# Shorter chains in the layer norms, key copies split over two DMA queues, and matmuls that nobody reads in the last waits, in an eight-core fp32 transformer layer

### Which function is being tuned?

```python
x = x + layernorm(attention1(layernorm(x)))   # x: (8, 1024, 128), 8 heads of 64, rope, causal
x = x + layernorm(ffn(layernorm(x)))          # two residual steps, four layer norms

def ffn(x):                                   # attention again: 8 heads of 16, not causal
    for e in range(4):                        # 256 rows of the sequence each
        xn = layernorm(x[e]) * w + b
        m = 128 // 2**e                       # 128, 64, 32, 16 input columns
        q, k, v = (xn[..., :m] @ W[:, :m].T + bias for W, bias in (q_, k_, v_))
    a = softmax(q @ k.T * scale) @ v
    return [pad(a[e][..., :m] @ o_w[:m, :m] + o_b[:m]) + x[e] for e in range(4)]
```

### What was edited?

In the norms, GpSimd no longer negates the mean: VectorE does it after its statistics, while GpSimd computes the variance term and the power; the output projection's norm and the last norm of half 1 use the mean and the reciprocal deviation directly, with no shift. The last norm of half 1 leaves ScalarE and GpSimd: VectorE subtracts the mean, waits for the power, and multiplies and adds the residual in one operation for each tile. For the keys of half 1, SyncE issues the copies of two heads of each group and ScalarE's queue those of the other two. Fourteen matmuls of 128x512, whose results nothing reads, come after the last `oev`, the last `o2T` and the last `aoT` (3, 8 and 3). The weights of the scheduler and its constants are new too, so the order of the items and their banks differ in the whole kernel.

```diff
+def shifted(n, c):
+
+    return n != "proj" and (n, c) != ("f", 1)
+
+
 def norm_of(n, c):
+    if (n, c) == ("f", 1):
+        return [("stats", n, c)]
     return [("stats", n, c), ("norm", n, c)] + ([] if n == "proj" else [("normp", n, c)])
 
 
 def normed(n, c):
+    if (n, c) == ("f", 1):
+        return [(("stats", n, c), "G")]
     return [(("norm", n, c), "V")] if n == "proj" else [(("norm", n, c), "A"), (("normp", n, c), "G")]
 
 
@@ -177,10 +186,16 @@
 HALVES = [i for c in range(2) for i in take_in(c) + values(c) + between(c) + project2(c) + finish(c)]
 
...
+IDLE = [
+    [("oev", 1, 1, 1), "A", 3], [("o2T", 1, 1, 1), "P", 8], [("aoT", 1), "P", 3],
+]
+FILLS = [("fill", k, j) for k, (_, _, count) in enumerate(IDLE) for j in range(count)]
+ALL += FILLS
...
+            if old[1:3] == (1, "k") and old[0] == "proj2":
+                out["A"].append((("issue", old[3]), "A"))
...
+        out["pow_done"] = 1 + (item[1] == "y") + 1 + shifted(*item[1:])
...
+SLACK, RESERVED, STAY = 0.47, 0, 580.6
...
+        def copy_rows(queue, item, heads):
+
+            _, c, w, g = item
+            src = hilo[:, SLOT_AT[item] % 2].bitcast(F32)
+            dst = (qs if w == "q" else ks)[c].bitcast(F32)
+            for h in heads:
+                rows = slice(2 * D2 * h, 2 * D2 * h + 2 * D2)
+                for k in range(2):
+                    part = 1 if w == "q" else k
+                    queue.dma_start(dst[2 * D2 * k:2 * D2 * k + 2 * D2, 4 * g + h, :], src[rows, part, :])\
+                        .then_inc(stacked2[c, w, g], 16)
...
+                copy_rows(sp, item, range(2 if (c, w) == (1, "k") else 4))
...
+                if k == "fill":
+                    before_it, engine, _ = IDLE[item[1]]
+                    if engine == "V":
+                        pe.wait_ge(vec_done, after("vec_done", before_it))
+                    elif engine == "A":
+                        pe.wait_ge(evac_done, after("evac_done", before_it))
+                    elif engine == "G":
+                        pe.wait_ge(pow_done, after("pow_done", before_it))
+                    mm(m[:, :], identr, y0t[:, half(0)], start=True, stop=True)
+                    return
...
+                elif item[0] == "issue":
+                    part = ("proj2", 1, "k", item[1])
+                    act.wait_ge(vec_done, after("vec_done", part))
+                    act.wait_ge(cleared, after("cleared", ("clear", "k", 1)))
+                    copy_rows(act, part, range(2, 4))
...
             def power(item):
                 _, n, c = item
-                pool.wait_ge(vec_done, after("vec_done", item))
+                if shifted(n, c):
+                    pool.wait_ge(link, after("link", item))
+                else:
+                    pool.wait_ge(vec_done, after("vec_done", item))
                 which, ts = slice(int(n != "y"), 2), tiles(c)
                 forms = [(0, 1.0, EPS), (1, 1.0 + EPS, EPS * EPS)] if n == "y" else [(1, 1.0, EPS)]
                 for k, times, plus in forms:
                     nc.gpsimd.tensor_scalar(var[:, k, ts], moments[:, ts, 1], times, plus, ALU.mult, ALU.add)\
                         .then_inc(pow_done, 1)
-                nc.gpsimd.tensor_scalar(lowmean[:, ts], moments[:, ts, 0], -1.0, 0.0, ALU.mult, ALU.add)\
-                    .then_inc(pow_done, 1)
-                pool.wait_ge(pow_done, after("pow_done", item) - 2)
+                pool.wait_ge(pow_done, after("pow_done", item) - 1 - shifted(n, c))
                 add(rstd[:, which, ts], var[:, which, ts], neghalf[:, which, ts], ALU.pow).then_inc(pow_done, 1)
-                pool.wait_ge(pow_done, after("pow_done", item) - 1)
-                m = lowmean[:, ts].unsqueeze(1)
-                add(shift[:, which, ts], rstd[:, which, ts], m.to_broadcast([P, 2, HT]) if n == "y" else m, ALU.mult)\
-                    .then_inc(pow_done, 1)
+                if shifted(n, c):
+                    pool.wait_ge(pow_done, after("pow_done", item) - 1)
+                    pool.wait_ge(vec_done, after("vec_done", item))
+                    m = lowmean[:, ts].unsqueeze(1)
+                    add(shift[:, which, ts], rstd[:, which, ts], m.to_broadcast([P, 2, HT]) if n == "y" else m, ALU.mult)\
+                        .then_inc(pow_done, 1)
 
             def normp(item):
                 _, n, c = item
...
                     last = V.bn_aggr(moments[:, t, :], st[:, t, :])
+                if shifted(n, c):
+                    last.then_inc(link, 1)
+                    ch.wait()
+                    last = V.tensor_scalar(lowmean[:, tiles(c)], moments[:, tiles(c), 0], -1.0, None, ALU.mult)
...
-                        last = V.tensor_scalar(dst(t), src(t), rstd[:, 1, t:t + 1], shift[:, 1, t:t + 1], ALU.mult, ALU.add)
+                        last = V.tensor_scalar(dst(t), src(t), moments[:, t, 0:1], rstd[:, 1, t:t + 1],
+                                               ALU.subtract, ALU.mult)
...
-                if k == "add":
+                if item == ("add", 1):
+                    for t in range(HT, NT):
+                        last = V.tensor_scalar(ya[:, t, :], ya[:, t, :], moments[:, t, 0:1], None, ALU.subtract)
+                    last.then_inc(link, 1)
+                    ch.wait()
+                    dve.wait_ge(pow_done, after("pow_done", ("stats", "f", 1)))
+                    for t in range(HT, NT):
+                        last = V.scalar_tensor_tensor(x1[:, t, :], ya[:, t, :], rstd[:, 1, t:t + 1], x1[:, t, :],
+                                                      ALU.mult, ALU.add)
+                elif k == "add":
                     dve.wait_ge(evac_done, after("evac_done", ("norm", "f", item[1])))
...
```

More of the change, by code:

```diff
@@ L179 @@
 WSPLITS = [("wsplit", p) for p in range(PAIRS + 1)]
+ISSUES = [("issue", g) for g in range(GROUPS)]
 BLANKS = [("blank",), ("mark1", 0), ("mark1", 1)]
 CLEARS = [("clear", "q", 0), ("clear", "k", 0), ("clear", "k", 1), ("clear", "q", 1)]
-ALL = (HALVES + WSPLITS + [("masks",), ("consts",)] + BLANKS + CLEARS + [i for n in range(STEPS) for i in rotated(n) + maxima1(n) + divide(n)]
+ALL = (HALVES + WSPLITS + [("masks",), ("consts",)] + BLANKS + CLEARS + ISSUES + [i for n in range(STEPS) for i in rotated(n) + maxima1(n) + divide(n)]
        + UNITS + PVS + OEVS + MAX2)
+IDLE = [
[3 more added lines that the diff above has]
+ALL += FILLS
 SPLITS = [i for n in range(STEPS) for i in rotated(n) if i[0] == "split"]
@@ L209 @@
     "resid": (1.6, 0.8), "fproj": (0.9, 0.47), "add": (0.65,), "store": (0.5,), "clear": (4.3, 0.5), "masks": (0.5,),
-    "consts": (1.3,), "blank": (1.8,), "mark1": (0.5,),
+    "consts": (1.3,), "blank": (1.8,), "mark1": (0.5,), "issue": (2.5,), "fill": (0.23,),
 }
@@ L245, in time_of @@
     if k == "stats":
-        return 1.35 if engine == "V" else 3.0 if item[1] == "y" else 2.0
+        return 1.35 if engine == "V" else 2.7 if item[1] == "y" else 1.7 if shifted(*item[1:]) else 1.4
+    if item == ("add", 1):
+        return 1.1
     if k == "wsplit" and item[1]:
         return 0.49 if engine == "A" else 1.24
+    if k == "proj2" and item[1:3] == (1, "k") and engine == "S":
+        return 2.5
     if k == "norm":
@@ L269, in lag_of @@
 def lag_of(item, engine):
-    return LANDING[item[0]] if engine == "S" else LATENCY[engine]
+    return LANDING["proj2" if item[0] == "issue" else item[0]] if engine == "S" or item[0] == "issue" else LATENCY[engine]
 def mode_of(item):
-    return item[0] in ("rot", "V", "max1", "unit1", "max2", "unit2")
+    return item[0] in ("rot", "V", "max1", "unit1", "max2", "unit2", "fill")
 def needs(item):
@@ L358, in needs @@
             out["P"] += [(("proj2", a, "q", h // 4), "S"), (("proj2", b, "k", h // 4), "S"), (("clear", "k", b), "S")]
+            if b:
+                out["P"].append((("issue", h // 4), "A"))
         if k == "top1" and item[1] >= 2:
@@ L422, in needs @@
             out["P"].append((("o2T", 0, GROUPS - 1, 1), "V"))
+    if k == "fill":
+        out["P"].append(tuple(IDLE[item[1]][:2]))
+    if k == "issue":
+        out["A"] += [(("proj2", 1, "k", item[1]), "V"), (("clear", "k", 1), "G")]
     if k == "v2p":
@@ L449, in freed_by_part @@
 def freed_by_part(item):
+    if item[0] == "fill":
+        return item, "P"
     if item[0] == "sum1":
@@ L533 @@
 DVE_FREES = ("y0T", "sum1", "rot", "max1", "v2p", "max2", "o2T", "fproj")
-PE_JOBS = ACT_FREES + DVE_FREES
+PE_JOBS = ACT_FREES + DVE_FREES + ("fill",)
 ACT_DOES = tuple(k for k in ACT_FREES if k != "oproj") + ("y0T", "wsplit", "split", "oev", "wts", "norm", "resid", "masks")
@@ L553, in increments @@
     out = {}
-    if k in PE_JOBS:
+    if k in PE_JOBS and k != "fill":
         out["m_ready"] = 1
@@ L562, in increments @@
     if k == "stats":
-        out["pow_done"] = 5 if item[1] == "y" else 4
+        out["pow_done"] = 1 + (item[1] == "y") + 1 + shifted(*item[1:])
     if k in POOL_TILES:
@@ L569, in increments @@
         out["cleared"] = H2
```

(10 more changed lines are left out.)

### What did one profiled run look like?

The page is one execution under the profiler, slowest core; times in us unless marked ns, Lnnn a source line. Parts: engine busy times, 40 slices in busy tenths (PEclk is TensorE's granted clock), DMA queues, the critical chain, the costliest instruction groups (busy, mean ns, idle before and its releaser), DMA issues.

```text
span 332.3 us, 6671 instructions; the slowest of 8 cores (328.7 to 332.3 us)
## 1 busy us (share of the span) xinstructions
PE 297.6 (90%) x1602; PEld 188.5 (57%) x1602; DVE 231.6 (70%) x422; ACT 155.7 (47%) x309; POOL 153.7 (46%) x219
## 2 busy tenths in 40 slices
PE   3469999999999999999999998879999999999940
PEld 3468786785767765665565643644444545544430
DVE  5445978989979679656768749567869788665232
ACT  2255241431344136363434545356565576676911
POOL 7694468645586789996998814000000000001103
PEclk9779999999999999999999999659999999999975
DMA  5956877644000430703000220134100000000011
GB/s 125 279 118 163 196 186 185 163 101 98 2 1 1 102 90 12 181 22 94 16 2 2 68 63 1 47 76 103 33 3 1 4 1 2 1 1 4 0 32 32
DMA packets 15259, 21.68 MB, mean 65 GB/s; under 512 B 3244, under 2 KB 6764, under 8 KB 15224
## 3 DMA queue, kind: packets, MB, share of 16 engines
q1 hardware_dynamic: 15224, 21.27, 26.6%
HBM read 3.81 MB, written 0.52 MB: 13 GB/s over the span
## 4 chain that ended last, share of the span: by engine, by line
PE 78%; DMA 5%; DVE 4%; issue 4%; SPq 3%; POOL 2%; ACT 2%; POOLq 0%; DVEq 0%; ACTq 0%
PE ring L1072 11%; PE ring L965 11%; PE attn L981 10%; PE attn L955 9%; PE ring L935 6%; PE ring L1021 5%; PE ring L1009 5%; PE ring L936 5%; DMA ot<-wqk_dram 4%; PE ring L1036 2%; PE ring L939 2%; PE ring L1025 2%; PE ring L902 2%; PE ring L1054 2%; PE ring L998 2%
## 5 line engine op out<-in xcount | busy, mean ns | idle before, releaser
L1131 ACT ACTIVATE probs<-ring 128x512 f32<-128x512 f32 (+1 forms) x208 | 107.9, 590 | 78.6 <-PE ring L965 31.6
L1508 DVE TENSOR_REDUCE mx<-ring 128x1 fp32r<-128x512 f32 x128 | 79.4, 683 | 25.8 <-PE ring L1072 25.4
L1268 POOL TENSOR_TENSOR probs<-probs 128x256 f32<-128x256 f32 (+2 forms) x64 | 58.6, 933 | 10.3 <-ACT probs L1131 7.1
L1307 POOL TENSOR_SCALAR var<-moments 128x4 f32<-128x4 f32 x10 | 2.3, 230 | 128.0 <-DVE moments L1403 127.8
L1464 DVE TENSOR_REDUCE mx<-ring 128x1 f32<-128x512 f32 x64 | 33.7, 581 | 11.2 <-PE ring L1021 8.4
L955 PE MATMUL attn<-probs,v 128*64 128x512 f32 (+3 forms) x192 | 36.2, 497 | 0.0
L981 PE MATMUL attn<-probs,v 128*32 128x512 f32 x256 | 34.1, 604 | 1.1 <-ACT probs L1131 0.9
L1286 POOL TENSOR_TENSOR rqk<-rtmp 128x256 f32<-128x256 f32 x32 | 25.1, 798 | 14.2 <-DVE rtmp L1441 13.4
L1441 DVE TENSOR_TENSOR rtmp<-ring,rope 128x512 f32<-128x512 f32 x32 | 21.5, 684 | 12.2 <-PE ring L1009 10.8
L1479 DVE RECIPROCAL ot<-ring 128x256 f32<-128x256 f32 x16 | 27.3, 1733 | 3.0 <-PE ring L1036 3.0
L935 PE MATMUL ring<-steps,k 128*128 128x512 f32 (+2 forms) x64 | 23.9, 374 | 1.7 <-DMA steps<-mrow 0.9
(11 more groups left out here) (131 smaller groups left out, 548.5 us busy)
## 6 DMA issues: line engine op xcount, KB each, us to landing
steps<-hilo SPq DMA_DIRECT2D x24, 256.0 KB, 3.7
steps<-hilo SPq DMA_DIRECT2D x24, 128.0 KB, 3.6
k<-hilo SPq DMA_DIRECT2D x8, 256.0 KB, 3.8
steps<-hilo SPq DMA_DIRECT2D x32, 64.0 KB, 2.0
rope<-rope_in_dram SPq DMA_DIRECT2D x2, 512.0 KB, 9.1
k<-hilo SPq DMA_DIRECT2D x8, 128.0 KB, 3.5
k<-hilo SPq DMA_DIRECT2D x16, 64.0 KB, 2.0
qs<-hilo SPq DMA_DIRECT2D x16, 64.0 KB, 2.0
```

Of the source, the lines that this page charges most:

```text
L1131: nc.scalar.activation(probs[:, SLOT_OF[u], c0:c1], bank_of(item)[:, c0:c1], ACT.Exp, scale=SCALE1 if item[0] == "unit1" else SCALE2).then ...
L1268: add(a[:, q0:], a[:, q0:], probs[:, SLOT_OF[u], c0:c0 + HALF - q0], ALU.add).then_inc(sum_done, 1)
L1508: last = V.tensor_reduce(mx2[:, a, b, HT * h + qb:HT * h + qb + 1], m[:, :], AX_X, ALU.max)
```

### How long did it take before?

| What | Value |
|---|---|
| Time, median of 3 runs | 335.7 us (334.61 to 336.1) |
| The profiled execution's own time | 334.12 us |
| Its span, slowest core | 332.3 us (all cores: 328.7 to 332.3) |
| PE busy | 297.6 us, 90% of the span |
| DVE, ACT, POOL busy | 70%, 47%, 46% |
| Chain that ended last | PE 78%, DMA 5%, DVE 4%, issue 4%, SyncE's queue 3%, POOL 2% |
| Granted TensorE clock, mean of the span | 0.945 to 0.964 of full speed |

### What was predicted before the run?

The prediction took TensorE to bound most of the span, with gains in two waits: 2.4 + 0.9 + 1.4 + 0.7 = 5.4 us, less 0.2 us, so 335.7 - 5.2 = 330.5 us, range 327.0 to 334.0.

### What happened to the run time?

The edit saved 2.6% of the run time.

| | Before | Changed |
|---|---|---|
| Time, median | 335.15 us (334.34 to 336.1, 4 runs) | 326.03 us (325.88 to 326.75, 4 runs) |
| Ratio | | 0.974 (95% interval 0.9714 to 0.9767) |
| Spans of the cores | 328.7 to 332.3 us | 322.7 to 324.3 us |
| PE busy | 297.6 us | 292.9 us, with fourteen more matmuls |

The kernel is 9.1 us faster, where 5.2 us were forecast; it lies 1 us under the forecast range.

What follows compares the result with a forecast made beforehand.

Steps and rivals of the forecast that it cites:

- one or two microseconds more: Whole kernel: the new order of all items can add or take this much; not in the sum.
- The 0.2 us for ScalarE's issues: Taken off the summed gain for ScalarE's time to issue the key copies between its exponentials.
- The wait for the last keys: TensorE's wait for the keys of the second half, before the first maxima matmul: forecast 3.3 us shorter.
- splitting the issue of the copies over two queues: Wait for second-half keys: four of eight copies on ScalarE's queue, about half of SyncE's 4.94 us, 2.4 us, leaves the chain.
- shorter chains in the two norms ahead: Norms before the second-half keys: no negation on GpSimd, and no shift in the output projection's; together some 0.9 us.
- the clock would fall all the same: Wait for second-half keys: the clock still falls there, so each microsecond of wait removed is probably worth one, no more.
- The tail: End of the kernel, where nothing overlaps: forecast 2.1 us shorter, by the last norm and the unread matmuls.
- the last norm's new form: Tail: no negation (0.3 us), fused multiply-add of 0.9 us for four tiles; ends at 328.1 not 329.5 us, 1.4 us gained.
- 0.7 us less by the unread matmuls: Tail: TensorE kept working while VectorE joins; transpose 0.63 not 1.09 us, projection 0.6 us less, minus 0.3 us delay.
- the 0.3 us that the transpose was to stand behind them: Tail: the last of eight unread fill matmuls gets in the way, costing 0.3 us.
- The middle of the kernel: Most of TensorE's span, busy nearly without a gap: little can be won; new waits there could cost over 6 us.

### Why the direction was right and the size wrong

**The main cause of the 9.1 us.** The change is two things: shorter chains in two waits, and a new order of all items. With the old order kept, the new norms, the unread matmuls and the split of the first key group's eight copies, half issued by SyncE and half by ScalarE, took the kernel from 333.84 to 328.1 us, 5.7 us. With the old code kept, the new order took it from 334.84 to 331.37 us, 3.5 us. Together this is 9.2 us, and the changed kernel gained 9.1 (335.15 to 326.03 us). That the sum comes out to 0.1 us is luck: the two parts are known to about 1.7 us each (ratios of 0.9815, interval 0.9761 to 0.9868, and 0.9895, interval 0.9846 to 0.9943), and by the ratios they are 2.9% together, against 2.6% for the whole change.

**The step that failed: the new order as a remainder of "one or two microseconds more", with no side and so no term in the sum.** It is worth 3.5 us by itself, over the top of what was allowed for it, and the time fell 1 us below the range. It is also what makes the second key group's split harmless: the full new code in the old order kept only 1.1 us (333.7 us). There ScalarE issued four copies for 2.73 us while TensorE waited 1.8 to 2.3 us for its exponentials, and with that group's copies left to SyncE 5.1 us came back by the ratios, 3.3 us of it on the median core behind the first maxima (100.6 to 97.35 us). In the new order TensorE has maxima to go on with while ScalarE issues, and waits 0.3 us at most.

**The 0.2 us for ScalarE's issues.** The prediction took this off as a price for copies between exponentials. In the new order the stretch from the first maxima against the last keys to the last copy out of the attention bank was 96.6 us with the copies split over SyncE and ScalarE and 96.4 us with all on SyncE, so the size was right there. It isn't a constant: in the old order the same stretch was 100.6 us with both groups split and 97.35 us with only the first.

**The wait for the last keys.** The forecast was 2.4 us less by splitting the issue of the copies over two queues and 0.9 us less by shorter chains in the two norms ahead. The wait shrank from 24.94 to 21.88 us, by 3.1. The split is 2.2 us of this (24.05 us with all copies on SyncE in the new order). The norms' shorter chain measured 0.6 us (24.62 us with the old code in the new order, to 24.05) where 0.9 was forecast: this term was mis-sized too, and the order gave the other 0.3 us. The forecast that the clock would fall all the same was right: 0.59 in the wait and 0.52 in the 6 us behind it, against 0.56 and 0.52 before. So a microsecond of wait was worth about one: with all copies back on SyncE the wait was 2.2 us longer and the kernel took 327.9 us, 1.9 more.

**The tail.** The forecast was 1.4 us less by the last norm's new form and 0.7 us less by the unread matmuls. It shrank from 13.4 to 11.2 us, by 2.2, so the sum was right by two misses that cancel. The last norm's form does what was said: from the end of the statistics to the end of the residual it took 4.0 us before (325.56 to 329.56) and 2.9 us after (318.75 to 321.64), 1.1 us less and not 1.4, as the fused operation took 1.14 us for four tiles and not 0.9. The unread matmuls made up for it: they are worth 1.1 us on the slowest core, not 0.7, and without them the kernel took 327.3 us, 1.3 us more. The transpose takes 1.09 us without them and 0.60 with them, the projection 1.85 and 1.03 us, so the projection gained 0.8 us and not 0.6; the 0.3 us that the transpose was to stand behind them is 0.2 us (it starts 0.33 us after the end of the join with them and 0.14 us without). The Trainium skill, in "TensorE: Matmul & The Clock Gate", section "What's actually happening", says that the clock is set by how busy the engine has been of late. The trace bears this out: behind the last copy out of the attention bank the granted clock was 1.00 up to the end of the projection with the unread matmuls, and 0.50 in the transpose and the projection without them.

**The middle of the kernel, said to hold "little" to win.** TensorE was busy 96.90 of 98.24 us in the last stretch before. The new order did the same 484 matmuls in 94.73 us busy, so a share of 99% was no bound: some tens of nanoseconds between the starts of matmuls, beyond the usual step, are counted as busy. The starts of the matmuls in the trace show it, counted from 30 matmuls behind the first key maxima on. A score matmul that follows a score matmul, or a maximum that follows a maximum, starts 286 ns after it on average (118 times before, 79 times after the change: 283 ns), where 234 to 240 ns is the usual step; a maximum and a score that follow each other are 257 ns apart (39 times) and 263 ns (78 times). The new order puts more steps into the short kind. All 157 steps together took 43.7 to 43.9 us on each core before and 42.9 us after; they took 42.7 us with the old code in the new order and 43.7 to 43.8 us with the new code in the old order, so these 0.9 us or so go with the order and not with the code. Why one kind of step is longer was not tested. The start of the kernel is another part: from 20 to 40 us, six of eight cores were at the lower clock for a part of the time in each of the four kernels in the old order, and one core of all 32 in the four kernels in the new order. The stretch from the start to output projection 1 was 191.6 to 192.2 us long in the old order and 190.9 to 191.5 us in the new one (medians of the cores). What in the order brings this isn't isolated.

### What carries over to other kernels?

When a change replaces a static order along with the code, the order is a cause of its own: freeze the old order as a table and run the new code in it, and the other way round, before the gain is put down to the code. Issuing copies from a compute engine's queue was paid here with 0.6 to 0.7 us of that engine's time for each copy; it was nearly free (0.2 us) only where the engine that waits for it had other work in its order at that moment. So look at what the matmul engine does next, and split only the group that something waits for.

### What did the runs show of the hardware that was not expected?

- A busy share of 99% on TensorE still held 2.2 us in 97: the same 484 matmuls, at the same mean clock of 0.97, were busy for 96.90 us in one order and 94.73 us in another. Steps of 286 ns on average between the starts of matmuls, where 234 to 240 ns is usual, count nearly whole as busy.
- A stall of TensorE costs more where the clock falls with it. With the second group split in the old order, TensorE stalled for 1.8 to 2.3 us on each core. On four cores the stretch from the first maxima against the last keys to the last copy out of the attention bank was 99.8 to 100.1 us long, 2.4 to 2.7 us over the 97.35 us without that split. On the other four, whose granted clock fell again, or had not come back, between 220 and 229 us, it was 101.2 to 102.1 us long, 3.8 to 4.7 us over.
- Fourteen unread matmuls under VectorE's join and ScalarE's copy cost 0.2 us of delay. With them the tail was 11.2 us long on every core, and without them 11.4 to 12.3 us, through the clock of a transpose and a projection that take 0.60 and 1.03 us at full clock and 1.09 and 1.85 us at the lower one.
